# Cross-attention layer norm: scale and shift per partition on ScalarE instead of per row on GpSimd

## What was changed

The rows `g1b` and `b1b`, spread over all partitions, give way to `g1c`, which holds g1 and b1 with one value for each partition and block of 128 channels. `zn` is transposed without scale and shift; ScalarE applies both when it takes the transposed tile out of PSUM, in two operations into a new tile `xnf` (SBUF), and rounds `xnf` to `xnTh` in a third. VectorE takes `xnTl` from `xnf` instead of PSUM. POOL keeps the power -0.5 alone.

```diff
@@ -556,7 +556,7 @@
         PSC = D ** -0.5
         P2SC = DH ** -0.5
         with ExitStack() as ph:
-            (Pr, PTh, PTl, P2, P2r, P2Th, P2Tl, x1s, x2s, rec, zn, xnTh, xnTl, z3, z3T, g1b, b1b, boutb, wr, brb, desc, base, sm, racc, oh, idx), _ = lay(TEMP, [
+            (Pr, PTh, PTl, P2, P2r, P2Th, P2Tl, x1s, x2s, rec, zn, xnTh, xnTl, z3, z3T, xnf, g1c, boutb, wr, brb, desc, base, sm, racc, oh, idx), _ = lay(TEMP, [
                 ("Pr", [P, S], F32),
@@ -572,8 +572,8 @@
                 ("xnTl", [P, D], F32R),
                 ("z3", [P, D], F32),
                 ("z3T", [P, D], F32),
-                ("g1b", [P, D], F32),
-                ("b1b", [P, D], F32),
+                ("xnf", [P, D], F32),
+                ("g1c", [P, 2 * KB], F32),
                 ("boutb", [P, D], F32),
                 ("wr", [P, KB, E], F32),
                 ("brb", [P, E], F32),
@@ -592,7 +592,7 @@
             far, pb, q8 = sm[:, 88:96], sm[:, 96:104], sm[:, 104:112]
 
             names = ("par_ld const_c g_mm g_hi g_lo s_mm s_max s_sh s_nb p_done rs_done tp_mm tp_hi tp_lo pv_mm "
-                     "x1_done st1_done mv1_done v1_done r1_done z_done zg_done zn_done xb_done zt_mm xn_hi xn_lo "
+                     "x1_done st1_done mv1_done v1_done r1_done z_done xn_aff xb_done zt_mm xn_hi xn_lo "
                      "sim_mm max2 nb2_done exp2 rs2_done p2_done t2_mm t2_hi t2_lo out_mm x2_done st3_done mv3_done "
                      "v3_done r3_done z3_done zt3_mm zt3_sb lg_mm lg_done mx3_done nmx3_done e8_done w8_done wm_done "
                      "oh_done gate_done rg_done cnt_mm far_done pb_done q1_done q2_done slot_done idx_done racc_done "
@@ -689,8 +689,8 @@
 
             @block.sync
             def _(sp):
-                sp.dma_start(g1b[:], row(g1).broadcast_to([P, D])).then_inc(Q["par_ld"], 16)
-                sp.dma_start(b1b[:], row(b1).broadcast_to([P, D])).then_inc(Q["par_ld"], 16)
+                sp.dma_start(g1c[:, 0:KB], g1.rearrange("(k p) -> p k", p=P), allow_slow_non_contiguous=True).then_inc(Q["par_ld"], 16)
+                sp.dma_start(g1c[:, KB:2 * KB], b1.rearrange("(k p) -> p k", p=P), allow_slow_non_contiguous=True).then_inc(Q["par_ld"], 16)
                 sp.dma_start(boutb[:], row(bout).broadcast_to([P, D])).then_inc(Q["par_ld"], 16)
                 sp.dma_start(wr[:], Wr.rearrange("(k p) e -> p k e", p=P)).then_inc(Q["par_ld"], 16)
                 sp.dma_start(brb[:], row(br).broadcast_to([P, E])).then_inc(Q["par_ld"], 16)
@@ -843,7 +843,7 @@
                         last.then_inc(Q["out_mm"], 1)
 
                 def z_turn(t):
-                    pe.wait_ge(Q["zn_done"], t + 1)
+                    pe.wait_ge(Q["z_done"], t + 1)
                     if not known_zero(t):
                         pe.wait_ge(Q["exp2"], 3 * (t - 1) + 1)
                     for k in range(KB):
@@ -970,8 +970,15 @@
                     a(Pr[:], BIG[:, o:o + S], ACT.Exp, bias=nb, scale=PSC, accum_out=ssum).then_inc(Q["p_done"], 1)
 
                 def xn_hi(t):
+                    if known_zero(t):
+                        act.wait_ge(Q["par_ld"], 80)
                     act.wait_ge(Q["zt_mm"], t + 1)
-                    a(xnTh[:], bank(5)[:, 0:D], ACT.Copy).then_inc(Q["xn_hi"], 1)
+                    for k in range(KB):
+                        d = slice(k * P, (k + 1) * P)
+                        last = a(xnf[:, d], bank(5)[:, d], ACT.Identity, bias=g1c[:, KB + k:KB + k + 1], scale=g1c[:, k:k + 1])
+                    last.then_inc(Q["xn_aff"], 1)
+                    act.wait_ge(Q["xn_aff"], t + 1)
+                    a(xnTh[:], xnf[:], ACT.Copy).then_inc(Q["xn_hi"], 1)
 
                 def g_hi(t):
                     act.wait_ge(Q["g_mm"], pairs(t))
@@ -1047,13 +1054,9 @@
                 last_row = pool.to_reg(N - 1)
                 pool.wait_ge(Q["par_ld"], 80)
 
-                def affine(t):
+                def rstd1(t):
                     pool.wait_ge(Q["v1_done"], t + 1)
                     g.tensor_tensor(r1, v1, mhalf[:, 0:1], ALU.pow).then_inc(Q["r1_done"], 1)
-                    pool.wait_ge(Q["z_done"], t + 1)
-                    g.tensor_tensor(zn[:], zn[:], g1b[:], ALU.mult).then_inc(Q["zg_done"], 1)
-                    pool.wait_ge(Q["zg_done"], t + 1)
-                    g.tensor_tensor(zn[:], zn[:], b1b[:], ALU.add).then_inc(Q["zn_done"], 1)
 
                 def residual(t):
                     g.tensor_tensor(xr[:, at(t * D, D)], x1s[:], boutb[:], ALU.add).then_inc(Q["xb_done"], 1)
@@ -1086,7 +1089,7 @@
 
                 def slot(s, odd):
                     if live(s - 1):
-                        affine(s - 1)
+                        rstd1(s - 1)
                     if live(s - 2):
                         norm(s - 2)
                     if live(s - 1):
@@ -1099,7 +1102,7 @@
                 slots_of(pool, slot, 1)
                 weights_lo(T - 1)
 
-                affine(T - 1)
+                rstd1(T - 1)
                 norm(T - 2)
                 residual(T - 1)
                 rstd3(T - 3)
@@ -1263,7 +1266,7 @@
 
                 def xn_lo(t):
                     dve.wait_ge(Q["xn_hi"], t + 1)
-                    v.tensor_tensor(xnTl[:], bank(5)[:, 0:D], xnTh[:].bitcast(F32), ALU.subtract).then_inc(Q["xn_lo"], 1)
+                    v.tensor_tensor(xnTl[:], xnf[:], xnTh[:].bitcast(F32), ALU.subtract).then_inc(Q["xn_lo"], 1)
 
                 def g_lo(t):
                     dve.wait_ge(Q["g_hi"], pairs(t))
```

## The program it belongs to

```python
def _layer_norm(x, gamma, beta):
    mu = jnp.mean(x, axis=-1, keepdims=True)
    var = jnp.mean(jnp.square(x - mu), axis=-1, keepdims=True)
    return (x - mu) * jax.lax.rsqrt(var + EPS) * gamma + beta
...
x = x + _L0_attn_ref(_layernorm(x, axis=-1), ...)        # x1
# cross-attention, on _layernorm(x1)
xn = _layer_norm(x, g1, b1)
cn = _layer_norm(context, g2, b2)
q = xn @ Wq
kv = cn @ Wkv
...
sim = jnp.einsum('bhid,bhjd->bhij', q, k) * scale
attn = jax.nn.softmax(sim, axis=-1)
...
x = x + out @ Wout + bout                                 # x2
# then the experts on _layernorm(x2)
```

## Baseline

| | |
|---|---|
| median of 3 runs | 403.86 us (403.52 to 405.33) |
| span of the profiled execution | 402.6 us |
| busy: PE, DVE, ACT, POOL | 366.3, 300.5, 195.6, 181.6 us |
| POOL, line 1054 (`zn` times `g1b`), 128x256, x16 | 11.8 us, mean 737 ns |
| POOL, line 1056 (`zn` plus `b1b`), 128x256, x16 | 11.7 us, mean 734 ns |
| POOL, line 1067 (`norm`), 128x512, x30 | 30.6 us, mean 1042 ns |
| ACT, line 974 (`xnTh` from PSUM), 128x256, x16 | median 375 ns |
| ACT, line 947 (exponential from PSUM), 128x154, x120 | mean 399 ns |

### Its profile

The page is one execution under the profiler, slowest core; times in us unless marked ns, Lnnn a source line. Parts: engine busy times, 40 slices in busy tenths (PEclk is TensorE's granted clock), DMA queues, the critical chain, the costliest instruction groups (busy, mean ns, idle before and its releaser), DMA issues. The chain is left out here.

```text
span 402.6 us, 8802 instructions
## 1 busy us (share of the span) xinstructions
PE 366.3 (91%) x2697; PEld 336.9 (84%) x2697; DVE 300.5 (75%) x937; ACT 195.6 (49%) x594; POOL 181.6 (45%) x227
## 2 busy tenths in 40 slices
PE   6799997898999999999999999999999977558991
PEld 6687787786999999999999999999999876458991
DVE  4989764446767787977978878778798887734884
ACT  2756653235445543545346444464355719106950
POOL 2978550025145162461632615426245786410365
PEclk9999999899999999999999999999999999869997
DMA  7906000100000000000000019400000000006111
GB/s 175 363 31 204 10 2 9 34 0 2 0 2 13 20 25 15 14 13 26 13 13 13 13 49 350 176 10 18 13 5 15 18 5 13 19 21 214 46 62 39
DMA packets 19097, 20.95 MB, mean 52 GB/s; under 512 B 2698, under 2 KB 17453, under 8 KB 18943
## 3 DMA queue, kind: packets, MB, share of 16 engines
q1 hardware_dynamic: 16447, 16.64, 13.1%
q0 software_dynamic: 1536, 2.90, 2.1%
q10 hardware_dynamic: 1088, 1.07, 0.8%
HBM read 13.48 MB, written 8.45 MB: 54 GB/s over the span
## 5 line engine op out<-in xcount | busy, mean ns | idle before, releaser
L947 ACT ACTIVATE P<-ps,sm 128x154 f32<-128x154 f32 x120 | 44.9, 399 | 42.6 <-DVE sm L1169 42.6
L1052 POOL TENSOR_TENSOR sm<-sm,mhalf 128x1 f32<-128x1 f32 x16 | 8.8, 551 | 111.8 <-DVE sm L1207 111.8
L970 ACT ACTIVATE Pr<-ps,sm 128x1024 f32<-128x1024 f32 x16 | 17.9, 1116 | 63.5 <-DVE sm L1242 63.5
L720 PE MATMUL ps<-VWh,P2Th 128*128 (+3 forms) x150 | 43.1, 288 | 0.8 <-DVE P2Tl L1139 0.8
L720 PE MATMUL ps<-VWh,P2Tl 128*128 (+3 forms) x150 | 42.4, 283 | 0.0
L720 PE MATMUL ps<-VWl,P2Th 128*128 (+3 forms) x150 | 42.2, 282 | 0.0
L720 PE MATMUL ps<-Vh,PTh 128*128 (+1 forms) x128 | 37.4, 292 | 1.0 <-DVE PTl L1128 1.0
L720 PE MATMUL ps<-Vh,PTl 128*128 (+1 forms) x128 | 36.2, 283 | 0.0
L720 PE MATMUL ps<-Vl,PTh 128*128 (+1 forms) x128 | 36.1, 282 | 0.0
L720 PE MATMUL ps<-KWh,xnTh 128*128 (+2 forms) x96 | 34.8, 363 | 0.3 <-DVE xnTl L1266 0.3
L720 PE MATMUL ps<-KWl,xnTh 128*128 (+2 forms) x96 | 33.5, 349 | 0.0
(11 more groups left out here) (256 smaller groups left out, 1227.4 us busy)
## 6 DMA issues: line engine op xcount, KB each, us to landing
slots<-init SPq DMA_DIRECT2D x16, 130.0 KB, 2.5
xr<-in_x SPq DMA_DIRECT2D x4, 512.0 KB, 8.8
W1raw<-in_L_ffn_W SPq DMA_DIRECT2D x2, 1024.0 KB, 8.5
W2raw<-in_L_ffn_W SPq DMA_DIRECT2D x2, 1024.0 KB, 10.8
out_rows<-rec SPq DMA_DIRECT2D x14, 128.0 KB, 1.7
rec<-slots SPq DMA_DIRECT2D x4, 260.0 KB, 5.7
rec<-slots ACTq DMA_DIRECT2D x4, 260.0 KB, 5.6
wkv<-in_L_xattn_Wkv SPq DMA_DIRECT2D x2, 512.0 KB, 7.8
```

Of the source, the lines that this page charges most:

```text
L720: return nc.tensor.matmul(o, a, b, start=first, stop=last)
L947: last = a(p2_of(t)[0][:, n * M:(n + 1) * M], bank(5 + g)[:, o:o + M], ACT.Exp, bias=nb2[:, n:n + 1], scale=P2SC, accum_out=ss2[:, n:n + 1])
L970: a(Pr[:], BIG[:, o:o + S], ACT.Exp, bias=nb, scale=PSC, accum_out=ssum).then_inc(Q["p_done"], 1)
L1052: g.tensor_tensor(r1, v1, mhalf[:, 0:1], ALU.pow).then_inc(Q["r1_done"], 1)
```

## Measured

Slower: a run takes 5.6% more time than it did.

The changed kernel took 427.75 us (median of 4 runs, 426.74 to 429.11) against 404.6 us: a ratio of 1.0557, with a 95% interval of 1.0515 to 1.0599. The profiled execution has a span of 427.1 us, against 402.6.

The account below looks back on a forecast made before the run. Bound: TensorE, nearly gapless, and an equally long loop through the other engines. VectorE's 0.8 to 1.5 us plus ScalarE's 0.7, less slack, gives 1.1 to 2.0 in some 13 slots, likeliest 18 us: 422 us, range 407 to 432.

Parts of the forecast that it names:

- The collision: POOL's softmax-row scaling moves from 209.32 to about 207.3 us, on top of VectorE's `zn`, which is held by 0.8 us.
- The operations behind `zn`: Small VectorE operations like the one-hot meet three other POOL operations: up to 1.1 us more before the maximum, 0.4 less behind.
- ScalarE's term: Two ScalarE operations added, less one merged, inside the loop: 0.7 us, estimated from the table's 375 and 399 ns.
- The slack: Gap between x2's store and TensorE's transposes waiting for it: about 0.15 us, taken off each slot's sum as 0.15 to 0.4.
- counter-case: VectorE isn't held, loses POOL waits (0.3 to 0.6 us a slot), slack takes ScalarE's 0.7: 402 us; faster given 0.07.

## Review

### Why the prediction was right, and where its sizes were off

- **The main cause.** The change took 1.47 us of POOL work out of each tile, work that nobody waited for, and lengthened the loop through VectorE and ScalarE. POOL's next operation now holds VectorE's `zn` and the one behind it, so the exponentials come 0.98 us later, counted from x1; ScalarE's three operations in place of one add 0.87 us behind them, so x2 is stored 1.85 us later (9.34 us after x1 instead of 7.49). TensorE, which had waited for neither, waits for both: 1.11 us for the exponentials and 0.53 for x2 in every second slot, and 1.5 us for x2 in the others, which also project two tiles for their scores. A slot went from 16.44 to 18.21 us; some 13 slots times 1.77 us are 23 us, and the kernel went from 404.6 to 427.75. Two runs show the halves: with POOL's work moved but the old single eviction (scale and shift left out) the kernel took 417.69 us, and with the three ScalarE operations but POOL kept busy as long as before 417.52, both against 404.91.

- **The collision was forecast, and took place.** The prediction said that POOL, without its two operations, would start its scaling of the softmax rows just when VectorE starts `zn`, and that `zn` would be held for 0.8 us. It went from 412 to 1122 ns, 0.71 us more, in all tiles from the third on. POOL's operation starts 0.07 us ahead of `zn`; both follow the same operation of POOL's own. With one wait for `zn` added ahead of POOL's scaling, and the same work done, the kernel took 417.95 us instead of 427.75. The held operations end 0.02 to 0.15 us after POOL's, and the maximum over 1024 values in PSUM took 1.21 us beside a busy POOL and 1.22 beside an idle one. The Trainium skill, "SBUF — State Buffer", section "Who interferes with whom", says that VectorE and GpSimd share a port pair, that between GpSimd and a VectorE instruction in a two-port mode whoever issues first holds the pair for the whole instruction, and that the other "fully blocks". The ends of the held operations agree with it; that `zn` ran in such a mode no run shows.

- **The operations behind `zn` were sized too roughly.** The prediction let them lose up to 1.1 us more before the maximum, and win 0.4 behind it. In the changed kernel only one of them is held for long, the routing operation right behind `zn`, by POOL's second operation: 159 to 1001 ns, 0.84 more. The one-hot gets 0.27 us shorter (535 to 270 ns) and the sum behind the maximum 0.31 (471 to 160 ns median). In all 0.71 + 0.84 - 0.27 - 0.31 = 0.97 us, and the exponentials come 0.98 us later: inside the forecast of 0.8 to 1.5.

- **ScalarE's term was too small.** Forecast 0.7 us, measured 0.87, from the end of the exponentials to x2. Half a tile does not take half the time: the operation with scale and shift takes 454 ns for 128 columns, where the plain copy took 375 for 256. The two take 0.80 us overlapped, and the rounding behind them waits for both and takes 0.42. By the Trainium skill, "ScalarE: Activation LUTs", section "What ACT_TABLE_LOAD costs", an activation takes 186 ns and 0.833 ns a column, 93 ns more for each per-partition operand, and neighbours overlap by 93 ns. The estimate from this page is 479 ns for each half and 0.87 us more in sum (two halves less one overlap); the trace is near it (454 ns, 0.87 us).

- **The slack was the step that failed most, and with it the path.** The prediction took 0.15 to 0.4 us a slot off the sum, from the gap between the end of x2's store (214.25 us) and the transposes that wait for it (214.40), as if x2 were the only thing through which a late VectorE reaches TensorE. In the slots without projection the exponentials reach it first, and there was no slack at all on that way: they come 0.98 us later and the transposes behind them start 0.98 us later. With POOL's part alone (417.69 us) those slots had no wait for x2, and were 0.97 us longer all the same. For x2 there was a little: with ScalarE's part alone (417.52 us) it came 0.87 us later and a slot got 0.84 us longer with projection and 0.74 without. The gap of 0.15 us that the prediction read is no slack but the time that TensorE takes to start after x2's end: in the run with a wait for `zn` (417.95 us), TensorE starts those transposes 0.15 us after it although it stands waiting. The prediction doesn't split its likeliest 18 us; the missing slack of some 0.2 us and the 0.17 us of ScalarE's term are about 5 us in 13 slots, the distance from there to the 23 measured, still in the range that ends at 432 us.

- **The way to a faster or equal kernel.** The prediction's counter-case was that VectorE isn't held at all, loses its old waits on POOL, and ends at 402 us. The order that gives this was made by hand (POOL's large operations behind VectorE's bias for the exponentials): VectorE's part got 0.61 us shorter than in the kernel before, but x2 still came 0.27 us later, since ScalarE's three operations cost more than those waits. The kernel took 411.31 us, 6.4 us above the kernel before. Of that, 2.4 us arise at the first tile, where TensorE waited for POOL's later work, and about 1 us in the last slot, where `z` was held (1.40 us instead of 0.41), as it is in the changed kernel without any added wait.

- **What the profiles leave over.** From the first to the last x1 the changed kernel took 25.1 us more: 1.3 us over the first three slots, 19.5 in the next eleven (1.78 each), 1.6 more in one of these whose granted clock fell, and 2.7 in the last. About 0.9 of those 2.7 us (an estimate, from the 1.8 us of the slots before) are a second collision that the prediction did not have: VectorE's `z`, the layer norm ahead of the experts, takes 1.41 us there instead of 0.41, beside POOL's first operation on the experts' weights. Ahead of the first x1 the changed kernel took 1.8 us less, and behind the last one 1.2 us more. The 1.8 us are not the change's: in the profiled execution of the kernel before, the first score matmuls ran at a lower granted clock (0.63 us instead of 0.39 for one; mean clock 0.93 against 1.00 from 62 to 88 us). The changed kernel with POOL's operations put behind the row maximum ran at 0.93 there too, and had its first x1 at 81.64 us, as the kernel before (81.60). The stretch behind the last x1 ran at a lower granted clock in the changed kernel, 0.87 against 0.91; how much of the 1.2 us this is was not measured.

### What to carry to other kernels

Work on an engine that nobody waits for may still keep that engine off a neighbour: before you remove it, look at what the engine does next, and whether VectorE then runs an operation that GpSimd's can hold. Look for a place in the same trace where that pair meets (here `z`, 1.34 instead of 0.41 us) and price the meeting from it; if the removal is wanted all the same, a wait can put the freed engine's next operation behind the one in the loop. And where a wait seems to have 0.1 to 0.2 us of slack, compare with how long a waiting engine takes to start after its releaser: it may be none. Ask too whether the same lateness reaches that engine earlier, by another wait: here by the exponentials, ahead of x2.

### What the runs showed that was not expected

- POOL hardly pays for a collision that VectorE pays for in full: its two operations took 2.09 us beside the held `zn`, and 2.04 otherwise, while VectorE lost 1.55 us to them.
- The start times of the profile do not settle to a tenth of a us who is held. With POOL's work moved and the old eviction, `z` in the last slot shows a start 0.09 us ahead of POOL's weight operation and still took 1.54 us, to 0.15 us behind its end; in the kernel before, with a start 0.16 us ahead, it took 0.41.
- Once in the changed kernel's profiled execution, behind waits of TensorE of 1.11 and 0.53 us, the granted clock fell from its upper level, 2.4 GHz, towards 1.2: the mean was 0.69 of full speed from 243 to 247 us, matmuls of 0.37 us took 0.59, and that slot took 1.6 us more than its like. Other slots with such waits kept the clock. Columns: stretch, length, busy us (count) of PE, PEld, DVE, ACT and POOL, granted clock, DMA.

```profile
240.00:243.00 3.00, 2.29 (x15) 2.08 (x16) 1.79 (x6) 2.40 (x6) 1.07 (x1) 0.85 0.13 44
243.00:247.00 4.00, 4.00 (x17) 3.63 (x16) 3.43 (x10) 1.34 (x3) 0.57 (x1) 0.69 0.00 0
```
